# Eight-core two-layer transformer kernel: copies of turned blocks, early rows and bias, later turns, a longer warm-up and a split rotor chunk

**Profile.** One profiled execution on the slowest core, in us unless ns is written; L12 is line 12 of the kernel. 1 busy time (PEld: TensorE's weight loads), 2 busy tenths in 40 slices (PEclk: granted clock), 3 DMA queues, 4 the chain that ended last, 5 costly groups with the idle time before them and its releaser, 6 DMA issues.

```text
span 2569.8 us, 33815 instructions; the slowest of 8 cores (2563.9 to 2569.8 us)
## 1 busy us (share of the span) xinstructions
PE 2494.0 (97%) x12416; PEld 1169.0 (45%) x12416; DVE 1223.3 (48%) x1407; ACT 743.7 (29%) x1084; POOL 472.1 (18%) x527
## 2 busy tenths in 40 slices
PE   8999998899999999999999999999998999999998
PEld 4554443444444444444444444444443444444443
DVE  5656645334444519144233021120387765676562
ACT  3454554333222207403242312213021122112210
POOL 0111111344578930000000000000012210221100
PEclk8999999999999999999999999999999999999999
DMA  8788756776676768322218021212732012201210
GB/s 213 184 205 207 186 169 217 223 215 203 215 229 193 225 190 135 59 91 58 66 36 158 20 82 39 60 44 55 132 78 82 25 66 74 83 25 66 74 66 33
DMA packets 132129, 307.37 MB, mean 120 GB/s; under 512 B 41728, under 2 KB 70784, under 8 KB 122752
## 3 DMA queue, kind: packets, MB, share of 16 engines
q1 hardware_dynamic: 93376, 189.33, 23.7%
q0 software_dynamic: 36288, 111.68, 19.1%
q10 hardware_dynamic: 2304, 4.20, 0.5%
HBM read 235.97 MB, written 109.05 MB: 134 GB/s over the span
## 4 chain that ended last, share of the span: by engine, by line
PE 84%; POOL 4%; issue 4%; DVE 4%; ACT 2%; DMA 2%; DVEq 0%; ACTq 0%; SPq 0%; POOLq 0%
PE ff_po L1194 17%; PE ff_ph L1176 17%; PE at_fe L539 9%; PE at_fe L574 9%; PE fg_ps L1545 8%; PE at_fe L525 4%; PE fg_po L1563 4%; PE fg_pm L1563 4%; PE fg_ps L1521 3%; PE fg_pm L1570 2%; PE fg_po L1570 2%; ACT at_a L660 1%; DVE at_ein L813 1%; POOL at_zp L359 1%; POOL at_zp L365 1%
## 5 line engine op out<-in xcount | busy, mean ns | idle before, releaser
L574 PE MATMUL at_fe<-at_fT,at_aT 128*128 128x512 bf16 x2048 | 455.5, 381 | 2.6 <-DVE at_xr L852 2.6
L1176 PE MATMUL ff_ph<-ff_xc,ff_sw 128*128 128x512 bf16 x2048 | 444.1, 379 | 3.8 <-ACT ff_hC L1237 3.8
L1194 PE MATMUL ff_po<-ff_sw,ff_hC 128*128 128x512 fp8e4 x2048 | 447.2, 379 | 0.3 <-ACT ff_sw L1229 0.3
L1176 PEld LDWEIGHTS ff_ph<-ff_xc,ff_sw 128*128 128x128 fp8e4 x2048 | 199.7, 98 | 245.4 <-issue 6.6
L574 PEld LDWEIGHTS at_fe<-at_fT,at_aT 128*128 128x128 bf16 x2048 | 199.7, 99 | 237.4 <-issue 11.5
L1194 PEld LDWEIGHTS ff_po<-ff_sw,ff_hC 128*128 128x128 bf16 x2048 | 199.3, 98 | 236.9 <-issue 1.4
L1237 ACT ACTIVATE ff_hC<-ff_ph,ff_b,at_a 128x512 bf16<-128x512 f32 x256 | 199.1, 780 | 261.4 <-PE ff_ph L1176 261.4
L539 PE MATMUL at_fe<-at_fC 128*128 128x512 bf16 x1152 | 261.3, 383 | 2.0 <-ACT at_fC L686 1.0
L1545 PE MATMUL fg_ps<-fg_xn,fg_win 128*128 128x512 bf16 x1024 | 230.1, 379 | 0.1
L1630 ACT ACTIVATE fg_acts<-fg_ps,fg_binc 128x512 bf16<-128x512 f32 x128 | 87.3, 689 | 457.2 <-DVE fg_dec L1714 450.6
L539 PEld LDWEIGHTS at_fe<-at_fC 128*128 128x128 bf16 x1152 | 111.6, 99 | 130.2 <-issue 8.8
(11 more groups left out here) (150 smaller groups left out, 2507.2 us busy)
## 6 DMA issues: line engine op xcount, KB each, us to landing
at_ein<-e_h SPq DMA_DIRECT2D x64, 1024.0 KB, 7.4
e_h<-at_est POOLq DMA_DIRECT2D x72, 512.0 KB, 7.6
at_xt<-x SPq DMA_DIRECT2D x32, 512.0 KB, 7.2
at_xr<-x POOLq DMA_DIRECT2D x32, 512.0 KB, 8.1
x1p_h<-at_xr POOLq DMA_DIRECT2D x32, 512.0 KB, 5.5
ff_xo<-x1p_h SPq DMA_DIRECT2D x32, 512.0 KB, 5.2
x_h<-ff_xo SPq DMA_DIRECT2D x32, 512.0 KB, 3.5
fg_xo<-x_h SPq DMA_DIRECT2D x32, 512.0 KB, 7.8
```

The costliest lines, as they stand in the source:

```text
L574: ins = tensor.matmul(pfe[i % 2][:, n * 512:(n + 1) * 512], aT[s % 2][:, t * 2048 + b * 512 + r * 128:t * 2048 + b * 512 + (r + 1) * 128], ...
L1176: ins = tensor.matmul(ph[r % 2][:], sw1[:, o:o + 128], xc[:, (q % 2) * 4096 + k * 512:(q % 2) * 4096 + (k + 1) * 512], start=(k == 0), sto ...
L1194: ins = tensor.matmul(po[i % 2][:, n * 512:(n + 1) * 512], hC(q)[:, j * 512 + s * 128:j * 512 + (s + 1) * 128], sw2[:, j * 1024 + n * 512: ...
```

**Old kernel.**

- time, median of 3 (least to most): 2571.35 us (2571.23 to 2748.31)
- the profiled execution: its own time / its span: 2571.36 us / 2569.8 us
- spans of the eight cores: 2563.9 to 2569.8 us
- mean granted TensorE clock of the cores: 0.989 to 0.991
- busy: PE / VectorE / ScalarE / GpSimd: 2494.0 / 1223.3 / 743.7 / 472.1 us
- chain of waits, by engine: PE 84%, POOL 4%, issue 4%, DVE 4%, ACT 2%, DMA 2%

**Computes.**

```python
xn = layernorm(x)
# layer 0
f = xn @ W + b
e = f @ f.T + clip(|i - j|, 0, 10) * 0.01
x = x + softmax(e) @ f + (gelu(xn @ binarize(w1).T + b1) @ binarize(w2).T + b2)
xn = layernorm(x)
# layer 1
v = xn @ Wv.T                                   # the rotor part
trace = cumsum(v * exp(1j * t * freqs), axis=time)
x = x + real(trace * exp(-1j * t * freqs)) @ Wo.T
logits = xn @ W_in.T + b_in                     # 8 trees of 255 nodes
x = x + (silu(logits) * on_path(logits > 0)) @ W_out.T
```

**Patch.** In the attention stage: (1) during the last chunk's scores, VectorE's copy of a turned block (`item(0, pos)`) comes ahead of the maxima of the same half block instead of behind it, and the one plain block's subtraction stays behind them; (2) the bias row and the first two rows of x are loaded, and added together, during the last scores instead of after them, for which the bias moves to another place in SBUF and the two halves of the later chunk buffers (`xc`, `xn`) swap roles; (3) in steps s the turns of s + 1 come two segments later, VectorE's copies of them too, and the sums of |w1| six segments later; (4) 160 warm-up matmuls run at the start instead of 80. In layer 1: (5) the third rotor job of chunk 1 is done in parts between the tree work of chunk 1, its fourth job after that work, and chunk 0's adds come earlier in VectorE's order.

```diff
@@ -221,7 +221,7 @@
     a16 = at("a16", 2 * 2048, BF16, 164 * K)
     ein = [at("ein%d" % b, 2048, F32, (64 + 8 * b) * K) for b in range(3)]
     xrs = [at("xr%d" % b, D, F32, off) for b, off in enumerate((88 * K, 92 * K, 184 * K))]
-    b2bc = at("b2bc", D, F32, 172 * K)
+    b2bc = at("b2bc", D, F32, 160 * K)
...
@@ -367,6 +367,14 @@
                     gpsimd.wait_ge(gp_zp, n_zp)
                     gpsimd.tensor_add(out=c, in0=c, in1=zp[:, 0:512]).then_inc(gp_z, 1)
 
+        def load_r(i):
+            gpsimd.dma_start(out=xrs[i % 3][:], in_=x_dram[i * 128:(i + 1) * 128, :]).then_inc(ld_r[i % 3], 16)
+
+        def add_b2(i):
+            gpsimd.wait_ge(ld_r[i % 3], 16 * (i // 3 + 1))
+            r = xrs[i % 3][:]
+            gpsimd.tensor_add(out=r, in0=r, in1=b2bc[:]).then_inc(gp_b, 1)
...
                     if q == NCH - 1 and a == 0 and h == 0:
                         for p in range(2):
                             gpsimd.wait_ge(st_s[p], 16 * 8)
+                        gpsimd.wait_ge(pe_tx, NTT)
+                        gpsimd.dma_start(out=b2bc[:], in_=d["d_b2_row"][0:1, :].partition_broadcast(128)).then_inc(ld_b2, 16)
+                    if q == NCH - 1 and a == 4 and h == 0:
+                        gpsimd.wait_ge(pe_e, 4 * _sb(3, 7) + 4)
+                        load_r(0)
+                        load_r(1)
+                    if q == NCH - 1 and a == 6:
+                        gpsimd.wait_ge(ld_b2, 16)
+                        add_b2(h)
...
-        gpsimd.dma_start(out=b2bc[:], in_=d["d_b2_row"][0:1, :].partition_broadcast(128)).then_inc(ld_b2, 16)
...
-        for i in range(3):
-            load_r(i)
-        gpsimd.wait_ge(ld_b2, 16)
-        add_b2(0)
-        add_b2(1)
+        load_r(2)
...
         tensor.wait_ge(ld_id, 16)
-        for _ in range(80):
+        for _ in range(160):
             tensor.matmul(pfe[0][:, 0:128], ident[:], ident[:], start=True, stop=True)
...
                         for nxt in range(8):
                             for h in range(2):
-                                if FILL[s + 1][nxt][1] and seg == 4 + 3 * nxt + h:
+                                if FILL[s + 1][nxt][1] and seg == 6 + 3 * nxt + h:
                                     if s == 0 and nxt == 0 and h == 0:
                                         tensor.wait_ge(dve_ct, 7)
                                     turn_a(s + 1, nxt, h)
...
@@ -881,6 +884,10 @@
             for a in range(q + 1):
                 for h in range(2):
                     n = 2 * a + h
+                    if q == NCH - 1:
+                        for pos in range(8):
+                            if FILL[0][pos][1] and n == min((13 + 3 * pos) // 2, 15):
+                                item(0, pos)
                     maxima(a, q, h)
...
-                            if n == min((13 + 3 * pos) // 2, 15):
+                            if not FILL[0][pos][1] and n == 15:
                                 item(0, pos)
...
             order = [(7.0, 2, 0)]
             for pos in range(8):
-                order.append((3 * pos + 5.5, 0, pos))
+                order.append((3 * pos + (7.5 if s + 1 < NCH and FILL[s + 1][pos][1] else 5.5), 0, pos))
             for r in range(3):
                 order.append((8 * (r + 1) + 0.5, 1, r))
             for jj in range(4):
-                order.append((3 * jj + 13.0, 3, jj))
+                order.append((3 * jj + 19.0, 3, jj))
...
@@ -1050,7 +1057,7 @@
         d = ctx.t
 
         def load_xc(q):
-            sync.dma_start(out=xc[:, (q % 2) * 4096:(q % 2 + 1) * 4096].rearrange("p (k t) -> p k t", k=NKT),
+            sync.dma_start(out=xc[:, (1 - q % 2) * 4096:(2 - q % 2) * 4096].rearrange("p (k t) -> p k t", k=NKT),
                            in_=xn_src[:, :, q * 512:(q + 1) * 512]).then_inc(ld_xc[q % 2], 16)
...
@@ -1715,19 +1722,28 @@
                                      scalar1=binc[:, j:j + 1], scalar2=0.0, op0=ALU.add, op1=ALU.is_gt).then_inc(dve_dec, 1)
                 if p:
                     masks(q, p - 1)
-                if q == 0:
+                if q <= 1:
                     if p == 1:
-                        rotor_turn(0, 1)
+                        rotor_turn(q, 1 + q)
                     elif p == 3:
-                        rotor_sum(0, 1, 0)
+                        rotor_sum(q, 1 + q, 0)
                     elif p == 5:
-                        rotor_sum(0, 1, 1)
+                        rotor_sum(q, 1 + q, 1)
                     elif p == 7:
-                        rotor_back(0, 1)
+                        rotor_back(q, 1 + q)
             masks(q, TREE_PAR - 1)
             if q == 0:
                 rotor(0, 2)
                 rotor(0, 3)
+                evict(0)
+                rotor(1, 0)
+                evict(1)
+                rotor(1, 1)
+                evict(2)
+                evict(3)
+                continue
+            if q == 1:
+                rotor(1, 3)
             for h in range(4):
                 if q + 1 < NCH:
                     rotor(q + 1, h)
```

More of the change, by code:

```diff
@@ L1063, in load_xn1 @@
                 sync.wait_ge(st_n[b], 16 * 2 * (q + 1))
-            sync.dma_start(out=fg_xn[:, q * 4096:(q + 1) * 4096].rearrange("p (k t) -> p k t", k=NKT),
+            sync.dma_start(out=fg_xn[:, (1 - q) * 4096:(2 - q) * 4096].rearrange("p (k t) -> p k t", k=NKT),
                            in_=xn1_out[:, :, q * 512:(q + 1) * 512]).then_inc(fg_ldxn[q], 16)
@@ L1176, in layer1 @@
                     ins = tensor.matmul(ph[r % 2][:], sw1[:, o:o + 128],
-                                        xc[:, (q % 2) * 4096 + k * 512:(q % 2) * 4096 + (k + 1) * 512],
+                                        xc[:, (1 - q % 2) * 4096 + k * 512:(1 - q % 2) * 4096 + (k + 1) * 512],
                                         start=(k == 0), stop=(k == NKT - 1))
@@ L1450, in load_xn @@
         sync.dma_start(
-            out=xn[:, b * NKT * 512:(b + 1) * NKT * 512].rearrange("p (k t) -> p k t", k=NKT),
+            out=xn[:, (1 - b) * NKT * 512:(2 - b) * NKT * 512].rearrange("p (k t) -> p k t", k=NKT),
             in_=xn_src[:, :, q * 512:(q + 1) * 512]).then_inc(ld_xn[b], 16)
@@ L1511, in v_tiles @@
                 tensor.wait_ge(ld_wv, 16)
-            x0 = (q % 2) * NKT * 512
+            x0 = (1 - q % 2) * NKT * 512
             for k in range(NKT):
```

**Estimate beforehand.** TensorE was taken to bound the kernel, busy 2494.0 of 2569.8 us; 20 + 3 + 8 + 11.5 - 2 + 2 = 42.5 us of gains gave 2529 us, range 2516 to 2550.

**Outcome.** The kernel now needs 1.3% less time.

The changed kernel takes 2536.36 us (median; 2536.17 to 2537.37) against 2571.23 us: the ratio is 0.9865, with a 95% interval of 0.9846 to 0.9885, so it is 1.1% to 1.5% faster, 34.9 us. (Executions in which one die ran slower are left out of every comparison here.) The span of the slowest core fell from 2569.8 to 2534.8 us.

A forecast was written before the change was run, and what follows sets the result against it.

The forecast's parts named there:

- Copies ahead of maxima and the early load should remove 20 us: Last scores and the stretch after: TensorE's transposes waiting 21.6 us for VectorE's copies would lose 20 us of waiting.
- 11 us for the copies: Last scores: about 11 us of transposes waiting where a VectorE copy stands behind maxima.
- 10 us for the early row: After the last scores: about 10 us of waits, VectorE held by the late first row and sums of |w1|.
- ScalarE and clock: Attention: 8 us of the 13.4 us of transposes waiting for ScalarE, and 3 us from slow clock after idling.
- the turns two segments later: Attention steps: later turns remove 8 us of the 13.4 us that transposes wait for ScalarE.
- My worry: Attention steps: VectorE's copies also come later, ahead of the subtraction feeding the next exponential, so only 8 of 13.4 us counted.
- The 9.49 us wait and its slow matmuls: Layer 1's output matmuls: evict(0) no longer behind two rotor jobs, removing 9.5 us of waiting and 2 us of clock.
- the 2 us that I feared behind chunk 1's tree: Layer 1: chunk 1's fourth rotor job ends about when its output matmuls want it, perhaps giving back 2 us.
- the longer warm-up: Start: it bridges an idle stretch, speeding 64 matmuls at 261 ns each against at most 236; 2 us counted.

**Why the prediction held in range but not in size.**

The forecast was 2529 us in a range of 2516 to 2550, a gain of 42.5 us; 2536.4 us and 34.9 us were measured. The main cause of the outcome: three parts of the change pay 12, 16 and 14 us alone (the copies ahead of the maxima, the later turns and sums, the layer 1 part; ratios 0.9953, 0.9937, 0.9947, together 0.984, about 42 us), and the fourth, the early loads and adds of rows, costs 11.0 us in the last scores and returns 3.9 behind them, which leaves 35 us. Those two are means of the cores' stretches in one profiled execution each; in the whole time, the changed kernel with rows and adds put back took 2531.5 us (ratio 0.9849 against 0.9865), and the 95% intervals of the two overlap. That the total came within 8 us is in part luck: the gain of the last scores was missing, and the stretch behind them gained more than was counted.

The step that came out otherwise: "Copies ahead of maxima and the early load should remove 20 us", counted as two gains that add. They work against each other.
- In the last scores I had 11 us for the copies. Put ahead of the maxima alone they brought the stretch from 53.8 to 42.0 us on the mean core. With the rows' loads and adds in the same stretch it is 53.2 us, next to nothing gained. With rows and adds put back behind the scores it is 42.2. The early loads make up 7.0 of the difference and the adds 4.0 (with the adds alone put back it is 49.2). The prediction priced the early load by what waited for it afterwards and never by what it ran beside. The signs were there before: stores whose buffers the next copies need go out in that stretch, and the DMA engines' busy share was 0.90, 0.98 and 0.97 in the three stretches of 10 us from 385 us. The share alone does not tell, though: with the rows late it is as high (0.99, 1.01, 1.00) and the stretch still takes 42.2 us. What differs is how long ScalarE's copies wait for the stores, 14.6 us on the mean core with the rows early and 7.3 with them late.
- Behind the scores I had 10 us for the early row and took the late row, with the sums of |w1|, as what held VectorE. It was the sums: the longest wait of TensorE there, 8.88 us, ended when VectorE had waited 12.70 us for the w1 that one of them needed, and that load had been issued only behind the rows. The kernel before with only turns, copies of them and sums later went from 92.1 to 80.9 us up to step 1's sum of exponentials, with the row still late. The early row adds 3.9 us to such orders (79.7 to 75.8 us in the changed kernel). So the gain was there, even larger (16.2 us, part of which I had counted under ScalarE and clock), but mostly by another part of the change.

Right in mechanism and size: the turns two segments later, for which I had 8 us of the 13.4 us behind ScalarE. From step 1 to step 6 the changed kernel is 9.7 us shorter on the slowest core and 8.7 in the mean, and 3.0 us of such waits are left there. My worry that VectorE's later copies would hold up the subtraction and the next exponential cost no more than a little. The end of the steps, from step 6 to the feed-forward, is longer by 1.7 us in the mean, in the changed kernel and with this part alone (3.3 and 2.2 us on the slowest cores), where I had nothing in the sum; that it comes from these copies was not shown.

Right: layer 1. The 9.49 us wait and its slow matmuls are gone. From the feed-forward to the end the mean core gains 11.2 us in the changed kernel and 11.1 with this part alone, against 9.5 forecast; the 2 us that I feared behind chunk 1's tree did not come. The slowest cores gain 9.6 and 12.3 us. The 2 us that the changed kernel's slowest core is short of are another wait, for chunk 0's decisions (2.95 us, 0.81 before). On the other cores of the same execution it is between 0 and 1.8 us, so it varies from core to core; what sets it was not pursued.

Wrong, small: the start. I had 2 us for the longer warm-up. It did raise the granted clock in the first turns; windows of the start on the slowest cores, the kernel before first (us, busy times, granted clock, DMA share, GB/s):

```profile
15.50:20.00 4.50, 3.26 (x31) 3.02 (x31) 3.66 (x7) 0.00 (x0) 0.00 (x0) 0.50 1.06 152
20.00:25.00 5.00, 3.95 (x13) 1.43 (x12) 1.02 (x2) 0.00 (x0) 0.00 (x0) 0.50 1.00 212
```

```profile
15.50:20.00 4.50, 2.39 (x32) 1.79 (x32) 4.06 (x8) 0.00 (x0) 0.00 (x0) 1.00 1.04 150
20.00:25.00 5.00, 3.78 (x12) 1.61 (x14) 0.59 (x1) 0.69 (x1) 0.00 (x0) 0.66 1.01 209
```

On the other cores of the changed kernel the clock is 0.65 to 1.00 in the first of these windows and 0.50 to 0.66 in the second. But the first turn of the last scores starts only 0.2 us earlier on the slowest core and 1.2 in the mean, and over all profiled kernels the four with 160 warm-up matmuls reach it at 384.2 us in the mean, the four with 80 at 384.5. The first 62 recorded matmuls take 15.13 us instead of 16.70 for 64, and what they save is spent waiting for VectorE's next normalised rows:

```profile
15.47 1.33 PE L465 MATMUL at_tx<-at_ident,at_xn 128*128 128x128 bf16 x16 [1.46 <-DVE at_xn L744]
...
21.22 15.13 PE L528 MATMUL at_fe<-at_xT,at_wn 128*128 128x512 bf16 x62 [1.43 <-DVE at_xT L753]
37.78 1.33 PE L465 MATMUL at_tx<-at_ident,at_xn 128*128 128x128 bf16 x16 [1.42 <-DVE at_xn L744]
```

The chain of waits leads from that last row back to a load of x, issued at 17.19 us and landed 16.04 us later, at a DMA share of 1.0: TensorE's clock was not what bounded the start. The warm-up was not undone by itself; this is read from the traces.

**What to carry to other kernels.**

Before a load is moved forward to free a wait behind it, look at the stretch that it moves into: what shares its queue there, how full the DMA engines are, and who waits for the transfers behind it. Here a load of two rows saved 3.9 us where it had been waited for and, with its adds, cost 11.0 us where it was put: 7.0 us with stores delayed whose buffers the next copies need, and 4.0 us with VectorE held beside the adds. When a wait can be removed either by bringing data earlier or by asking for it later, the second costs no bandwidth: the later turns and sums alone took 11 us off the stretch behind the last scores. And before a late transfer is blamed, look in the waiting engine's own order for what stands in front: here it was a sum whose data came later still.

**What the runs showed of the hardware.**

A maximum on VectorE of 128 x 512 f32 with both inputs in SBUF takes 0.69 us in the usual case and 3.02 to 3.08 us when a 2.35 us GpSimd add over SBUF runs beside it; in the changed kernel all eight cores show such a one of 3.08 us, and with the adds moved away it is 0.69 us again. The Trainium skill, in "SBUF — State Buffer", section "SBUF: two separate sides", says that the port pair which the two engines share is an exclusive lock held for a whole instruction, where VectorE has two SBUF inputs: by that rule, the trace agrees, since 3.08 is about the one's time plus the other's (0.69 + 2.36). By the recorded starts the maximum began first on every core, by 0.11 to 0.17 us, and it was still the longer one; which of two such instructions waits is not to be read from these starts.

A store issued close behind other transfers lands late: a 512 KB store of scores took 23.15 us behind two 512 KB row loads, against a median of 9.4 us for this transfer over the run and 14.2 to 18.9 us for the slowest store of that stretch, by core, without the row loads. The Trainium skill, in "DMA: Bandwidth & Descriptors", section "Issuing engines are not separate DMA queues", has transfers issued by any engine run and interleave on the same 16 DMA engines; the traces agree in direction, but weakly: the 1024 KB block loads issued by SyncE landed after 12.4 to 13.6 us in the last scores (medians by core), against 11.1 to 13.2 us with GpSimd's row loads put back behind them. In the kernel before it is 7.4 to 12.1 us, but there the stretch ran at a slower pace.
